# Certificate, composed weights, decision and output of a vision-tower kernel put into one phase

## The edit

The three phases become one (tail_phase), so no engine waits for all others at the old seams. The statistics of the tiles stay on VectorE, in the certificate's steps. In a step, VectorE now folds the tile, takes its statistics, then the difference of the next tile, and the maxima of the tile three before (two before in the old order). The base products and the 16 blocks leave the steps and follow them; the decision's one-row transpose stands among the base products. The transform matrices are loaded first, and the basis and the base weights whole, into places of their own, with no wait for a freed buffer. A block is added and split in place; four PSUM banks hold composed blocks (two before); four of 16 low parts go to VectorE. The coefficients are made at tile 11 instead of tile 1. The first tile's normalisation comes ahead of the blocks and its transposes among them. The output's loop is as before. The core of the diff (the branch with the rolls is moved unchanged):

```diff
         def block_of(w, u):
 
-            return w[:, u // 2, (u % 2) * 512:(u % 2) * 512 + 512]
+            half, k = divmod(u, KC)
+            return w[:, k, half * 512:half * 512 + 512]
+
+        def bank_of(u):
+
+            return 4 + (u + 2) % 4
+
...
+                for t, name in ((fwd, "fwd"), (inv, "inv")):
+                    sp.dma_start(t[tuple([slice(None)] * len(t.shape))], d[name]).then_inc(d_c, 16)
                 for e in range(EF):
                     for t, name in ((co0, "L1_ffn_coefs0"), (m0, "L1_ffn_mask0"), (co1, "L1_ffn_coefs1"), (m1, "L1_ffn_mask1")):
                         sp.dma_start(t[:, :, e, :], d[name][e, :, :].rearrange("(k o) r -> o k r", o=P)).then_inc(d_co, 16)
-                for t, name in ((fwd, "fwd"), (inv, "inv")):
-                    sp.dma_start(t[tuple([slice(None)] * len(t.shape))], d[name]).then_inc(d_c, 16)
-                for k in range(4):
-                    load_basis(k)
+                for k in range(KC):
+                    sp.dma_start(basis[:, k, :], d["basis"][k * P:(k + 1) * P, :]).then_inc(d_ba[k // 4], 16)
                 sp.dma_start(enc[0:R0, :], d["L1_ffn_enc0"]).then_inc(d_en, 16)
-                for k in range(4, KC):
-                    sp.wait_ge(s_ba, k - 3)
-                    load_basis(k)
-                for u in range(4, NU):
-                    sp.wait_ge(s_we, u - 3)
-                    load_wt(u)
+                for u in range(0, NU, 4):
+                    for j in range(4):
+                        sp.dma_start(block_of(wt, u + j), d["L1_ffn_W_base"][((u + j) % KC) * P:((u + j) % KC + 1) * P, (u // KC) * 512:(u // KC) * 512 + 512]).then_inc(d_wt[u // 4], 16)
+                sp.dma_start(bias[:, :], d["L1_ffn_b_base"].rearrange("(a n) -> a n", a=1).to_broadcast([P, L])).then_inc(d_b, 16)
...
-                for t in range(C + 2):
-                    if 1 <= t <= C:
-                        add_squares(t - 1)
-                    if t == 1:
+                    G.tensor_tensor(block_of(wlo, u), block_of(wt, u), block_of(whi, u).bitcast(F32), ALU.subtract).then_inc(s_wlo, 1)
+
...
+                for t in range(C):
+                    add_squares(t)
+                    if t == C - 1:
+                        deviations()
+                    if t == 11:
                         coefficients()
-                    if t == C + 1:
-                        deviations()
-                    for u in BLOCKS.get(t, ()):
+                deviation(0, 0)
+                for u in range(KC):
+                    if u not in ON_DVE:
                         low_block(u)
+                for u in range(KC, NU):
+                    if u == 13:
+                        deviation(0, 1)
+                    if u not in ON_DVE:
+                        low_block(u)
+                pool.wait_ge(d_b, 16)
+                for p in range(2):
+                    add_bias(0, p)
...
-                V.memset(z[:, :, K1:K1 + 1], 0.0)
-                for t in range(C + 2):
-                    if t < C:
-                        differences(t)
-                        statistics(t)
-                        fold_tile(t)
-                        aggregate(t)
-                    if t >= 2:
-                        extremes(t - 2)
-                    for u in BLOCKS.get(t, ()):
-                        add_block(u)
...
+                def decide():
+                    dve.wait_ge(s_red, C)
+                    dve.wait_ge(s_dev, 1)
...
+                    V.tensor_tensor(block_of(wt, u), ps[:, bank_of(u), :], block_of(wt, u), ALU.add).then_inc(s_we, 1)
+
+                def low_block(u):
+                    dve.wait_ge(s_whi, u + 1)
+                    V.tensor_tensor(block_of(wlo, u), block_of(wt, u), block_of(whi, u).bitcast(F32), ALU.subtract).then_inc(s_wld, 1)
...
+                V.memset(z[:, :, K1:K1 + 1], 0.0)
+                differences(0)
+                for t in range(C + 3):
+                    if t < C:
+                        fold_tile(t)
+                    if t < C:
+                        statistics(t)
+                    if t + 1 < C:
+                        differences(t + 1)
+                    if t < C:
+                        aggregate(t)
+                    if t >= 3:
+                        extremes(t - 3)
+                decide()
+                rolls()
+                norm(0, 0)
+                normalise(0, 0)
+                for u in range(NU):
+                    add_block(u)
+                    if u - 2 in ON_DVE:
+                        low_block(u - 2)
+                    if u == KC + 2:
+                        low_x(0, 0)
+                low_block(NU - 1)
+                norm(0, 1)
+                normalise(0, 1)
+                low_x(0, 1)
...
-                for t in range(C + 2):
-                    if t < C:
-                        transposes(t)
-                    if 1 <= t <= C:
-                        forward(t - 1)
-                    if t >= 2:
-                        inverse(t - 2)
-                    if t in BASES:
-                        base(BASES[t])
-                    for u in BLOCKS.get(t, ()):
-                        compose(u)
...
+                def base(k):
+                    if k == 0:
+                        pe.wait_ge(s_ws, 1)
+                    if k % 4 == 0:
+                        pe.wait_ge(d_ba[k // 4], 64)
...
+                    half, kc = divmod(u, KC)
+                    if u == 0:
+                        pe.wait_ge(d_en, 32)
+                        pe.wait_ge(s_wfe, 1)
+                    if u == 2:
+                        pe.wait_ge(s_red, C)
+                    if u >= 4:
+                        pe.wait_ge(s_we, u - 3)
...
+                    if isinstance(i, int) and i == 0:
+                        if p == 0:
+                            pe.wait_ge(s_wlo, 6 * half + 6)
+                            pe.wait_ge(s_wld, 2 * half + 2)
+                            pe.wait_ge(s_we, NU - 1 + half)
...
-                transposes(0, 0)
+                for t in range(C + 2):
+                    if t < C:
+                        fold_transposes(t)
+                    if 1 <= t <= C:
+                        forward(t - 1)
+                    if t > C:
+                        base(0)
+                    if t >= 2:
+                        inverse(t - 2)
+                for k in range(1, 4):
+                    base(k)
+                flag_row()
+                for k in range(4, KC):
+                    base(k)
+                for u in range(NU):
+                    compose(u)
+                    if u == KC:
+                        transposes(0, 0)
...
+                for t in range(C + 1):
+                    if t < C:
+                        evict(t)
+                    if t >= 1:
+                        squares(t - 1)
+                    if t == 12:
+                        masks()
+                act.wait_ge(s_d, 1)
+                A(ex[:, :, :], ex[:, :, :], ACT.Exp).then_inc(s_e, 1)
+                evict_base()
+                for u in range(NU):
+                    high_block(u)
+                    if u == KC + 1:
+                        evict_x(0, 0)
+                evict_x(0, 1)
...
-        core_phase(nc, d, cst, s4d_out, qkv_out, H, down, uplo, upr, d_a, wohi, wolo)
...
-        lag_phase(nc, d, cst, H, stats, bound, means, rstds, coef, whi, wlo)
-        shift_phase(nc, d, cst, H, bound, means, rstds, scale, shift)
-        output_phase(nc, d, cst, H, scale, shift, whi, wlo, out)
+        core_phase(nc, d, cst, s4d_out, qkv_out, H, down, uplo, upr, d_a, wohi, wolo, stats)
+        tail_phase(nc, d, cst, H, stats, out)
```

More of the change, by code:

```diff
@@ L634, in __init__ @@
                 self.core, self.wo, self.lora = at < C, 1 <= at <= C, 2 <= at <= C + 1
+                self.done = 3 <= at <= C + 1
                 self.ahead, self.ahead2, self.first = at + 1 < C, at + 2 < C, at == 0
@@ L1105, with tail_phase @@
 CLEAR = 120.0
-def lag_phase(nc, d, cst, HO, stats, bound, means, rstds, coef, whi, wlo):
+def tail_phase(nc, d, cst, HO, stats, out):
     ctx = ExitStack()
@@ L1114, in lag_phase @@
         ident, eps, nhalf = cst["ident"], cst["eps"], cst["nhalf"]
[L1115 to L1120, removed]
@@ L1121, in lag_phase @@
-        enc = sb("enc", [RR, L]); wf = sb("wf", [RR, L]); wt = sb("wt", [P, 4, 512]); we = sb("we", [P, 2, 512])
-        ps = ctx.enter_context(nc.psum_tensor("ps4", [P, 8, 512], F32))
+        h2 = HO[:, :].rearrange("p (c l) -> p c l", l=L)
+        bound = sb("bound", [P, 3, C])
+        means, rstds, scale, shift, var = (sb(name, [P, C]) for name in ("means", "rstds", "scale", "shift", "var4"))
+        least = sb("least", [P, C]); r2 = sb("r25", [P, C]); flag = sb("flag", [P, 1]); one = sb("one5", [1, 1]); onei = sb("onei", [1, 1], U32)
@@ new lines, in tail_phase @@
+        ex = sb("ex", [P, C, NV])
+        with ExitStack() as early:
```

(216 more changed lines are left out.)

395 lines of the change are left out of this document (120 added, 275 removed).

## The program it belongs to

```
h = h + autocorrelation(layernorm(h))       # top-6 circular lags by FFT, softmax of their values, weighted rolls
h = h + ffn(layernorm(h))                   # x @ W_base.T + b + 0.5 * sum_e irfft(x @ enc.T @ (coefs_e * mask_e).T)
```

## The kernel as it stood

| | before |
|---|---|
| median of 3 executions | 1280.33 us |
| the profiled execution | 1277.23 us |
| its span in the profile | 1275.4 us |
| TensorE (PE) busy | 1095.6 us, 86% |
| VectorE (DVE) busy | 810.8 us, 64% |
| ScalarE (ACT) busy | 563.0 us, 44% |
| GpSimd (POOL) busy | 408.7 us, 32% |
| mean granted TensorE clock | 0.931 of full speed |
| PE busy / granted clock, 906 to 1000 us | 60.18 us / 0.83 |
| PE busy / granted clock, 1000 to 1052 us | 34.17 us / 0.73 |
| PE busy / granted clock, 1066 to 1073 us | 0.37 us / 0.50 |
| PE busy / granted clock, 1110 to 1250 us | 140.00 us / 1.00 |

### Profiler output for the unedited kernel

One profiled execution on the slowest core, in us unless ns is written; L12 is line 12 of the kernel. 1 busy time (PEld: TensorE's weight loads), 2 busy tenths in 40 slices (PEclk: granted clock), 3 DMA queues, 4 the chain that ended last, 5 costly groups with the idle time before them and its releaser, 6 DMA issues. The chain is left out here.

```text
span 1275.4 us, 19218 instructions
## 1 busy us (share of the span) xinstructions
PE 1095.6 (86%) x6299; PEld 877.2 (69%) x6299; DVE 810.8 (64%) x1739; ACT 563.0 (44%) x1789; POOL 408.7 (32%) x370
## 2 busy tenths in 40 slices
PE   2369999999992799999999999999477564999998
PEld 1258888888881577777777777777354452888887
DVE  5787686776634677777777777775535544545443
ACT  6464434444203777677776777765021211101100
POOL 0554454554421232323232333322021324222220
PEclk8579999999996999999999999999589776999999
DMA  7113323222266111111111111200250111010111
GB/s 255 33 42 107 107 76 106 93 87 104 93 146 136 44 52 43 41 41 42 51 43 41 41 41 51 59 23 19 20 178 17 49 34 34 33 49 33 49 49 50
DMA packets 76358, 83.37 MB, mean 65 GB/s; under 512 B 26336, under 2 KB 53472, under 8 KB 76304
## 3 DMA queue, kind: packets, MB, share of 16 engines
q1 hardware_dynamic: 76304, 82.70, 20.9%
HBM read 53.32 MB, written 29.36 MB: 65 GB/s over the span
## 5 line engine op out<-in xcount | busy, mean ns | idle before, releaser
L704 POOL TENSOR_TENSOR pr<-pr,rsum 128x512 f32<-128x512 f32 x128 | 133.2, 1040 | 312.4 <-DVE rsum L737 312.4
L1062 ACT ACTIVATE pr<-ps,mx 128x128 f32<-128x128 f32 x512 | 181.1, 377 | 12.0 <-DVE mx L732 12.0
L458 PE MATMUL ps<-whi,xhi 128*128 128x512 f32 x384 | 151.9, 396 | 0.6 <-DVE xlo L281 0.6
L460 PE MATMUL ps<-whi,xlo 128*128 128x512 f32 x384 | 150.5, 392 | 0.0
L459 PE MATMUL ps<-wlo,xhi 128*128 128x512 f32 x384 | 150.5, 392 | 0.0
L730 DVE TENSOR_TENSOR ps<-ps,mask 128x512 f32<-128x512 f32 x128 | 89.4, 698 | 86.9 <-PE ps L895 86.3
L1056 ACT ACTIVATE pT<-ps 128x512 f32<-128x512 f32 x128 | 77.1, 603 | 124.3 <-PE ps L902 123.7
L201 POOL TENSOR_TENSOR qkv<-qkv,rp 128x512 f32<-128x512 f32 (+1 forms) x48 | 65.8, 1370 | 160.1 <-DVE rp L304 159.3
L1062 ACT ACTIVATION_READ_ACCUMULATOR pr<-ps,mx 128x1 f32 x512 | 111.7, 218 | 0.0
L928 PE MATMUL ps<-wohi,ohi 128*128 128x512 f32 x256 | 101.5, 397 | 2.8 <-DVE uplo L756 1.6
L1659 PE MATMUL ps<-weffhi,xhi 128*128 128x512 f32 x256 | 102.4, 400 | 1.4 <-DVE xlo L1605 1.4
(11 more groups left out here) (257 smaller groups left out, 2374.3 us busy)
## 6 DMA issues: line engine op xcount, KB each, us to landing
qkv_out<-qkv SPq DMA_DIRECT2D x48, 256.0 KB, 2.0
s4d_out<-ST SPq DMA_DIRECT2D x16, 512.0 KB, 3.2
x<-s4d_out SPq DMA_DIRECT2D x16, 512.0 KB, 3.3
q<-qkv_out SPq DMA_DIRECT2D x32, 256.0 KB, 2.5
h<-s4d_out SPq DMA_DIRECT2D x16, 512.0 KB, 4.0
out<-o SPq DMA_DIRECT2D x16, 512.0 KB, 2.6
wraw<-in_L_attn_Wq SPq DMA_DIRECT2D x1, 4096.0 KB, 18.7
woraw<-in_L_attn_Wo SPq DMA_DIRECT2D x8, 512.0 KB, 11.9
```

The lines of the kernel that those rows point to most:

```text
L458: M(out, xhi[:, k, :], whi[:, k, n], start=(k == 0), stop=False)
L460: last = M(out, xlo[:, k, :], whi[:, k, n], start=False, stop=(k == KC - 1))
L704: G.tensor_tensor(tile, tile, rsum[:, (s - 1) % 2, :].unsqueeze(2).to_broadcast([P, 4, T]), ALU.mult).then_inc(s_pn, 1)
L1062: last = A(pr[:, g % 2, j, :], ps[:, B_S + g % 2, j * T:(j + 1) * T], ACT.Exp, bias=mx[:, g % 2, j:j + 1], scale=-1.0, accum_out=rsum[:, g ...
```

## Forecast, written ahead of the run

The prediction took the tail from attention's end to the first output product as bound by waiting, not an engine; its terms summed to 94 us in place of 166, 72 us less, giving 1208 us (range 1199 to 1221).

## Measured

Run time went down by 4.9%.

| | before | after |
|---|---|---|
| median | 1279.78 us (4 executions) | 1217.43 us (4 executions, 1216.93 to 1218.13) |
| ratio after to before | | 0.9513, 95% interval 0.9498 to 0.9528 |
| the profiled execution / its span | 1277.23 / 1275.4 us | 1216.93 / 1215.1 us |
| mean granted TensorE clock | 0.931 | 0.945 |
| end of attention to the first maxima | 20.8 us | 11.8 us |

The change made the kernel 62 us faster. The four stretches are differences of starts in the two timelines (before: 914.63, 935.44, 1058.10, 1080.76 us and the span 1275.4; after: 914.37, 926.15, 976.69, 1016.11 us and the span 1215.1); they add up to 360.8 and 300.7 us. More than the whole gain lies in the steps (72 us), and 9 us more in the fill ahead of them; the last two stretches lost 21 us.

A forecast was written before the change was run, and what follows sets the result against it.

The forecast's parts named there:

- The cause that it named: Certificate steps: VectorE and TensorE work in series, 6.74 us a tile; later maxima and an early next difference should overlap them.
- Fill 12 us: Start of the tail: with the transform matrices loaded first, the pipeline fills in about 12 us.
- Thirteen steps and the drain: Certificate: thirteen more steps make 48 us; last products and basis products up to the flag row about 8 us.
- The margin of 0.3 us a step: Certificate steps: 3.7 us taken for each, above VectorE's 3.4 us, for VectorE meeting GpSimd's additions.
- Branch and first normalisation: After the flag row: the branch (4.0 us) and first tile's normalisation make 9 us; other basis products lie under it.
- 16 blocks at 1.1 us: Composed blocks before the output: 1.1 us each with addition, high and low parts on three engines, 17 us.
- half clock: Strongest opposing case: TensorE, waiting each step, stays at half clock; loop, basis and blocks double, near 1290 us; slower 0.02.
- the output's own loop is untouched: Output's loop, from 1080.76 us to the end in the kernel before: claimed unchanged, no time gained or lost.
- Statistics on VectorE: Certificate steps: the statistics stay inside VectorE's 3.4 us and set the step.

## Afterwards

### Why the prediction was right, and where it missed 9 us

The forecast was 1208 us (1199 to 1221) and faster; measured were 1217.4 us, 62 us less than before instead of 72.

**The cause that it named is the main cause, but it needs its partner.** The prediction said that VectorE and TensorE took turns in each certificate step, because the maxima of the tile two before stood in VectorE's queue ahead of the next fold, and that the new order would let them overlap. That is shown by taking it away: the changed kernel with VectorE's old order took 1276.4 us, against 1279.4 us before and 1217.4 us with the new order. A step is 3.37 us in place of 6.73 us. But the same new order put into the old kernel took 1262.1 us against 1280.0 us: there the base products and the blocks still stand in the steps, and they hold the step at 5.1 us (TensorE never idle) or 10.3 us (VectorE's fold behind the additions). In the old order this work lay in the gaps in which an engine waited anyway, so moving it out alone bought 4 us of tail, and the order alone 16; both together bought 60.

**The terms of the sum up to the flag.** Fill 12 us: measured 11.8, where it was 20.8 before; TensorE's wait of 6.8 us for the transform matrices is gone. Thirteen steps and the drain, 48 and 8 us more: the flag's row transpose (the decision's one row) began 67.5 us after the end of attention, where the sum had 68. That this met is in part luck: the thirteen steps took 45.0 us and the drain 10.7 us. The margin of 0.3 us a step for VectorE meeting GpSimd was not needed in the steady steps (3.37 us); two steps, with the coefficients on GpSimd, took 4.8 and 4.1 us.

**Branch and first normalisation, 9 us:** the branch and the normalisation ended 8.9 us after the flag row began (981.85 to 990.76 us).

**The mis-sized term: 16 blocks at 1.1 us, 17 us.** From the end of that normalisation to the first output product it took 25.4 us. The forecast took the price from a pair of blocks in the kernel before (1.98 us for two) and named half clock only as a danger, above all to the certificate's steps. There it did not come (clock 1.00). It came in the blocks, which are products of 40 rows: TensorE was busy without a break, and the clock still fell to 0.50, for 26.5 us at the least. With the blocks' operands padded with zeros from 40 to 128 rows, and nothing else changed but two memsets on GpSimd (the stretch from the last maxima to the blocks stayed 13.68 us), the clock stayed at 1.00, the blocks and the transposes among them took 16.0 us, and the kernel 1207.9 us. That is the price that the forecast had assumed. That it is also the forecast's time is chance: the stretch up to the first output product took 92.0 us where the sum had 94, and the output's loop was still some 3.5 us longer than before.

**The term put at nothing: "the output's own loop is untouched".** Its code is, but its operands lie at another place in memory. From the first product to the end it took 199.0 us in place of 194.6 us, each product 395 ns in place of 389 ns. Moving the weights and the x operands back to their old place modulo 256 bytes gave 389 ns and 194.3 us (one execution). Moving the weights by 32 bytes to a multiple of 64 did not (394 ns). A kernel with both repairs, the padding and the old place, was not run. By the spans of the two profiled executions the kernel gained 60.3 us (1275.4 less 1215.1) where the forecast had 72: for the most part these two misses, 8 and 4 us. The medians lie 62.4 us apart.

**Statistics on VectorE.** They are 1.2 us of the 3.37 us that VectorE needs a step; TensorE's own work in a step is 3.09 us (its transposes start that far apart in the first steps, where VectorE is ahead). So they set the step, as forecast, but by only some 0.3 us a tile; a kernel without them was not run.

### What to carry to other kernels

Where two engines hand a tile back and forth, read the queue of each: what stands ahead of the item that the other one waits for, and what could stand behind it. Here one step more of lag and the next tile's work behind the hand-over halved the step. Work that fills an engine's waiting time is nearly free there, and so costs nothing until the waiting goes: then both changes have to be made together, and tried alone each looks poor. When work moves into a stretch of its own, price it by the clock that such work gets there, and after any move of buffers look again at the pace of loops whose code did not change.

### What the runs showed of the hardware

- TensorE's clock fell from 1.00 to 0.50 during back-to-back products of 40 rows with eight transposes among them (busy 21.20 of 21.20 us at 0.50), and was still at 0.50 in the first 5.3 us of products of 128 rows. With zero rows added to make 128, same columns and same wait ahead, it stayed at 1.00. The Trainium skill (TensorE: Matmul & The Clock Gate, Part 1: The HAM clock gate) has this clock fall after idling. This trace does not agree: the one idle time near it, 1.25 us ahead of the first block, is the same in the padded kernel, whose clock did not fall.
- Products of 512 columns ran 1.5% slower (395 for 389 ns) with their operands at another place in a partition, at full clock, and at the old speed (389 ns, one execution) with the old place modulo 256 bytes.
- VectorE's fold, 0.41 us alone, took 1.45 and 1.48 us beside two of GpSimd's subtractions; the second fold ended at 1020.02 us, just behind the second subtraction (1019.75 us). This agrees with the Trainium skill (SBUF — State Buffer, Who interferes with whom), by which an instruction of VectorE with two operands in SBUF contends with one of GpSimd that reads SBUF, under an exclusive lock.
